# A two-block transformer tower on one core: the experts' first layer as 128 inputs and two row tiles of 64, and parameters loaded during attentions

## The chip, the cores and the metric

The kernel runs on one core of one Trainium2 chip. The metric is the device time of one execution in microseconds, taken as the median of several executions. Everything is computed in fp32, except where the kernel itself splits a number into bfloat16 pieces. Engines are named as the profile names them: PE (TensorE matmul), PEld (its weight loads), DVE (VectorE), ACT (ScalarE), POOL (GpSimd), SP (SyncE), and a q behind a name is that engine's sequencer (SPq issues most DMA transfers).

## The reference, cut to what matters

The input is 4 x 512 token numbers. N is 2048 tokens, C = 192 channels, 12 heads.

```python
h = tok_ref(x)                        # table rows of 768, W1, gelu, W2 -> 192 channels
h = h + mix_attn(layernorm(h))        # keys go through a 192-part Gaussian mixture (logsumexp)
# ffn block
x1 = layernorm(h) * ln1_w + ln1_b ... # causal attention, then 8 experts, top 2, with capacity
h  = h + ffn(layernorm(h))
h  = h + diff_attn(layernorm(h))      # 24 half heads, softmax_1 - lambda * softmax_2, head rms, subln
h  = h + moe(layernorm(h))            # 16 experts, top 4
# an expert, ffn block:  F = 768
a = gelu(xb @ fc_w[e] + fc_b[e]);            out = a @ pj_w[e] + pj_b[e]
# an expert, last block: 768 columns, glu and linear parts of 384
hid = t @ mlp1_w[e].T + mlp1_b[e]
a = g * sigmoid(1.702 * g) * (l + 1.0), g = min(hid[::2], 7), l = clip(hid[1::2], -7, 7)
out = a @ mlp2_w[e].T + mlp2_b[e]
```

Each attention projects q, k and v (192 x 192 each), takes scores over 512 keys, a softmax and a weighted sum of values, and ends with a 192 x 192 output projection. The mixture's tables are an exponential of logvar, a product with the means and a log softmax of the coefficients. Lambda is the exponential of one dot product of two vectors minus that of another, plus a constant.

## The kernel before, in words

The program is a chain of blocks. Between two blocks all engines meet, so a block starts when the last engine of the block before it is done, and inside a block each engine runs its own list of instructions, tied to the others by semaphores. In order of time: `embed`; `normalise` n0; `project_qkv` p0; `mixture_tables`; `mixture_keys` (the longest stage, 1196 us); `attend` a0; `project_out` o0; n2, p1, a1 (causal), o1; n3, the router, the token lists, `experts` m0 (40 tiles of 128 tokens), `combine`; `attention_lambda`; n4, p2, a2 (24 half heads), `head_rms`, o2; n6, the router, the lists, `experts` m1 (80 tiles), `combine`, and the store of the output. h, the sum of the residual path, stays in SBUF except during `mixture_keys`.

`project_qkv` starts with six or seven loads of weights and biases on SP and PE waits for all of them. `normalise` with an affine part loads gain and shift at its start. `project_out` loads bo and the four parts of Wo, which POOL has cleared before; DVE adds the bias to the residual in one instruction (L1357), and PE fills two PSUM slots in turn, which DVE empties. `mixture_tables` and `attention_lambda` are blocks that only load and compute small tables.

`attend` works in units of one group of four heads over one sequence of 512 (a1 skips masked parts). In one unit PE makes scores twice, once for the row maxima (L1043, reduced by DVE) and once transposed (L1064), which ACT turns into exponentials (L1125); PE multiplies these with the values and a column of ones (L1080). Behind a unit, the row maxima of the next one go back into the query tile (L1138 copies them out of PSUM, L1131 sends them), and the sums of exponentials go to a tile of their own by four small transfers (L1147), from which reciprocals are made and sent back (L1157). Before, ACT's queue issues these transfers, between its exponentials. Chunks of q and k (one for the first units, three are held) are loaded by SP, six transfers each, as soon as the last exponentials' scores of the unit that held the buffer are done.

`mixture_keys` squares, on ACT and POOL, keys against 192 mixture parts, and takes maxima on DVE, exponentials on ACT and sums on PE. Its pairs of tiles go round a ring of `OWN + 4` buffers, of which the last ones are lent from h and vals, which must have been spilled to DRAM before they are written.

`experts` goes over tiles of 128 tokens of one expert. POOL gathers a tile's rows from DRAM (L1727, two buffers) and scatters the result with an add (L1736). SP loads the expert's first-layer weights for the tile (L1713, and its bias as one row, L1714) into a ring of four. PE turns the rows (L1755), runs the first layer with the weights as the stationary side and 128 tokens as the moving one (L1770), and, one tile behind, the second layer (L1779). The 192 inputs are contracted as two parts of 96; the second has a 97th row of ones, against which the bias stands. Each fp32 matmul of the code is two instructions in the trace, so the 12 matmuls of a tile's first layer are 24 there. ACT makes the gelu in m0 as one activation over 768 columns; in m1, DVE clips the two halves out of PSUM (L1828, L1829), ACT takes the sigmoid and DVE multiplies (L1833, L1838). DVE also moves the turned rows out of PSUM (L1816), ACT the result (L1868).

## Time and profile before

| | us |
|---|---|
| median of 3 runs | 3147.59 (3145.33 to 3152.56) |
| the profiled execution, its own time | 3155.17 |
| its span | 3153.4 |
| embed to p0 | 0 to 141.6 |
| mixture tables | 141.6 to 153.7 |
| mixture keys | 153.7 to 1349.4 |
| a0, o0 | 1349.7 to 1576.4 |
| n2, p1, a1, o1 | 1577.8 to 1856.2 |
| n3, router, lists, experts m0, combine | 1856.5 to 2158 |
| lambda | 2159.7 to 2167.2 |
| n4, p2, a2, head rms, o2 | 2167.2 to 2689.4 |
| n6, router, lists, experts m1, combine, store | 2690.5 to 3153 |

Because of the blocks the span is a sum of stages, and each stage has its own limit: ACT in the mixture keys, PE and ACT in the attentions, PE in the experts, the arrival of weights at the start of most small blocks. Over the span PE is busy 82%, DVE 68%, ACT 57% and POOL 50%; those shares say little about any one stage.

### The profile page before, as it was taken

To read this page: it belongs to the slowest core of one execution; us is meant where nothing else is said; L and a number is where in the kernel's file an instruction comes from. 1 tells how busy PE (TensorE), PEld (TensorE's weight loads), DVE (VectorE), ACT (ScalarE), POOL (GpSimd) and SP (SyncE) were. 2 spreads that over 40 slices of the span, in tenths; PEclk is the share of its full clock that TensorE was granted. 3 is DMA by queue.
4 is the path that set the end of the run, shared out by engine and by line. 5 is a ranking of instruction groups with operands and counts; after the bars stand their busy time and mean duration, and the time that the engine had idled before them with its cause. 6 is when DMAs were issued, how large, how long until landed. Compare 5 with 4: busy or idle time off the path is not lost. (4 is left out here: it accounts for less than half of the span.)

```text
span 3153.4 us, 36985 instructions
## 1 busy us (share of the span) xinstructions
PE 2596.3 (82%) x11736; PEld 1420.9 (45%) x11737; DVE 2152.7 (68%) x2846; ACT 1801.4 (57%) x2246; POOL 1575.5 (50%) x980
## 2 busy tenths in 40 slices
PE   7649999999998999878668856995699996469996
PEld 4323333333433333312334455992222222369996
DVE  2599999999999999367466533115777744666665
ACT  0399999999999999546334511222276660012221
POOL 2179999999999999500010002541001111036664
PEclk9779999999999999979877967996699986579997
DMA  2320000000000000142023124662422100259984
GB/s 91 113 71 0 0 1 0 10 1 0 0 1 10 0 1 0 41 96 58 5 78 75 44 87 108 153 126 78 111 48 48 33 3 4 82 132 199 200 198 123
DMA packets 111044, 191.58 MB, mean 61 GB/s; under 512 B 29514, under 2 KB 84616, under 8 KB 108800
## 3 DMA queue, kind: packets, MB, share of 16 engines
q1 hardware_dynamic: 81108, 159.20, 18.9%
q0 software_dynamic: 24320, 27.78, 5.0%
q10 hardware_dynamic: 5484, 2.96, 0.4%
q8 instruction: 68, 1.11, 0.2%
q14 instruction: 64, 0.52, 0.1%
HBM read 147.79 MB, written 43.45 MB: 61 GB/s over the span
## 5 line engine op out<-in xcount | busy, mean ns | idle before, releaser
L810 PE MATMUL mk_total<-mk_buf,ident 128*128 128x512 f32 x1856 | 823.1, 599 | 119.7 <-ACT mk_buf L679 90.7
L810 PEld LDWEIGHTS mk_total<-mk_buf,ident 128*128 128x128 f32 x1856 | 348.0, 191 | 589.6 <-issue 381.9
L787 POOL TENSOR_TENSOR mk_buf<-mk_buf,mk_neg_max 128x2048 f32<-128x2048 f32 x135 | 612.3, 4560 | 0.0
L728 DVE SCALAR_TENSOR_TENSOR mk_lowest<-mk_buf,tab,mk_lowest 128x1024 f32<-128x1024 f32 x425 | 546.7, 1286 | 46.0 <-ACT mk_buf L673 12.1
L1183 DVE TENSOR_REDUCE a_top<-a_slot 128x2 f32<-128x1024 f32 (+3 forms) x384 | 419.8, 1121 | 148.7 <-PE a_slot L1043 101.4
L1125 ACT ACTIVATE a_pt<-a_score 128x512 f32<-128x512 f32 (+3 forms) x768 | 374.8, 563 | 185.0 <-PE a_ctx L1080 67.8
L673 ACT ACTIVATE mk_buf<-keys,tab 128x1024 f32<-128x1024 f32 x388 | 458.2, 1234 | 1.9 <-PEq L537 1.9
L1770 PE MATMUL m_e_hid<-m_e_xrT,m_e_w 96*128 96x128 f32 (+1 forms) x2880 | 348.8, 278 | 0.0
L1770 PEld LDWEIGHTS m_e_hid<-m_e_xrT,m_e_w 96*128 96x128 f32 (+1 forms) x2880 | 337.5, 193 | 6.9 <-issue 3.2
L683 ACT ACTIVATE mk_buf<-mk_buf,tab 128x1024 f32<-128x1024 f32 x270 | 294.5, 1142 | 9.0 <-POOL mk_buf L787 9.0
L1043 PE MATMUL a_slot<-a_ks,a_qs 72*128 72x512 bf16 (+4 forms) x768 | 243.1, 394 | 60.8 <-DMA a_ks<-k_pieces 42.9
L1064 PE MATMUL a_score<-a_qs,a_ks 75*128 75x512 bf16 (+4 forms) x768 | 247.4, 381 | 32.6 <-ACT a_pt L1125 30.4
L1012 POOL CAST a_top_all<-a_top 128x16 bf16<-128x16 f32 x48 | 9.4, 196 | 529.4 <-PE a_score L1064 325.4
L1736 POOL DMA_INDIRECT m_sums<-m_e_y,m_put x120 | 190.3, 1586 | 142.0 <-ACT m_e_y L1868 129.4
L734 DVE SCALAR_TENSOR_TENSOR mk_buf<-mk_buf,tab,mk_snap 128x1024 f32<-128x1024 f32 x194 | 239.0, 1275 | 0.7
L1080 PE MATMUL a_ctx<-a_pt,vals 128*32 128x512 f32 (+3 forms) x1536 | 202.6, 600 | 18.9 <-ACT a_pt L1125 10.1
L1814 DVE TENSOR_TENSOR m_e_picked<-m_e_xr,m_hot 128x16 f32<-128x16 f32 (+1 forms) x120 | 20.7, 173 | 283.2 <-PE m_e_xt_ps L1755 283.2
L1856 ACT ACTIVATE m_e_gate<-m_e_glu 128x384 f32<-128x384 f32 x80 | 41.8, 523 | 257.9 <-DVE m_e_glu L1828 257.9
L679 ACT ACTIVATE mk_buf<-mk_buf 128x2048 f32<-128x2048 f32 x97 | 184.6, 1903 | 5.3 <-DVE mk_buf L734 5.3
L1779 PE MATMUL m_e_y_ps<-m_w,m_e_act_sb 128*128 x960 | 176.5, 327 | 2.3 <-DVE m_e_act_sb L1838 1.4
L1043 PEld LDWEIGHTS a_slot<-a_ks,a_qs 96*128 96x128 bf16 (+1 forms) x768 | 66.0, 102 | 223.9 <-issue 141.3
L1727 POOL DMA_INDIRECT m_e_xr<-m_x_rows,m_get x120 | 118.3, 985 | 90.1 <-DVE m_e_xrT L1816 87.8
(329 smaller groups left out, 3707.4 us busy)
## 6 DMA issues: line engine op xcount, KB each, us to landing
m_e_w<-in_moe_w SPq DMA_DIRECT2D x120, 576.0 KB
a_ks<-k_pieces SPq DMA_DIRECT2D x144, 64.0 KB, 2.7
a_qs<-q_pieces SPq DMA_DIRECT2D x132, 64.0 KB, 2.7
q_pieces<-p_piece SPq DMA_DIRECT2D x72, 96.0 KB, 1.9
a_ks<-k_pieces SPq DMA_DIRECT2D x36, 192.0 KB
a_qs<-q_pieces SPq DMA_DIRECT2D x33, 192.0 KB
m_sums<-mk_scaled SPq DMA_DIRECT2D x16, 384.0 KB, 4.8
k_pieces<-p_piece SPq DMA_DIRECT2D x64, 96.0 KB, 1.9
```

The lines of the kernel that those rows point to most:

```text
L673: nc.scalar.activation(pair(q)[:, u, :], keys[:, q // (C // 2), :], ACT.Square, scale=column(0, q, u), bias=column(1, q, u)).then_inc(squa ...
L683: nc.scalar.activation(pair(q)[:, u, :], pair(q)[:, u, :], ACT.Exp, scale=-1.0, bias=column(2, q, u)).then_inc(exped, 1)
L728: nc.vector.scalar_tensor_tensor(out=out, in0=pair(q)[:, j % 2, :], scalar=column(2, q, j % 2), in1=lowest[:] if j else snap[:], op0=ALU.s ...
L734: nc.vector.scalar_tensor_tensor(out=pair(q)[:, u, :], in0=pair(q)[:, u, :], scalar=column(2, q, u), in1=snap[:], op0=ALU.subtract, op1=AL ...
L787: nc.gpsimd.tensor_tensor(pair(q), pair(q), neg_max[:, (n - 1) % 2, :].unsqueeze(1).to_broadcast([P, 2, W]), ALU.subtract).then_inc(off_po ...
L810: mm = nc.tensor.matmul(total[n % 2][:, w:w + 512], k["ident"][:], pair(q)[:, u, w:w + 512], start=p == 0 and u == 0, stop=False)
L1043: mm = nc.tensor.matmul(slot[n % 2][:, a, 0:k_to(qt)], qs[0:K0, j % R, hh * S + qt * P:hh * S + (qt + 1) * P], ks[0:K0, j % R, hh * S:hh * ...
L1064: mm = nc.tensor.matmul(score[e % 3][:, lo:S], ks[0:K0 + 3, j % R, hh * S + kt * P:hh * S + (kt + 1) * P], qs[0:K0 + 3, j % R, hh * S + lo ...
L1080: mm = nc.tensor.matmul(ctx[VP * l:VP * l + VP, lo:S], vals[:, b * TPB + kt, (4 * c + l) * VP:(4 * c + l + 1) * VP], pt[:, unit % PT, l, l ...
L1125: nc.scalar.activation(pt[:, unit % PT, l, lo:S], score[e % 3][:, lo:S], ACT.Exp, scale=scale)\
L1183: nc.vector.tensor_reduce(top[:, t % 2, qt, l:l + 2], slot[n % 2][:, :, 0:k_to(qt)], axis=AX.X, op=ALU.max).then_inc(slot_free[n % 2], 1)
L1770: mm = nc.tensor.matmul(hid[par][:, o, f * P:(f + 1) * P], w1[0:rows, r, c, o * FH + f * P:o * FH + (f + 1) * P], xrT[0:rows, par, c, :], ...
```

## The change

**Parameters.** Weights, biases, gains and shifts get one set of tiles that live through the whole kernel (`par`). A block that needs them no longer loads them; they are loaded "ahead" by SP in an earlier block: those of p0 in `embed`, those of o0, p1 and n2 in a0, of o1, p2 and n3 in a1, of o2, n6 and the head norm in a2. **Tables.** The work of `mixture_tables` and `attention_lambda` is done in `embed`, with ACT's queue issuing the tables' loads. **mixture_keys** has a ring of 19 buffers rather than 20, and ACT and POOL wait for the spill before the first lent one.

```diff
+        par[name] = sb("par_" + name, [HC, 2, C], F32)
...
@@ -145,6 +166,11 @@
                 sp.dma_start(w2[:], d["tok_W2"]).then_inc(weights_in, 16)
                 sp.dma_start(b1[:], d["tok_b1"]).then_inc(weights_in, 16)
                 sp.dma_start(b2[:], d["tok_b2"].partition_broadcast(P)).then_inc(weights_in, 16)
+                for i in range(4):
+                    sp.dma_start(vecs[:, i, :], d["diff"]["lambdas"][i, :].partition_broadcast(P)).then_inc(vecs_in, 16)
+                for to, source in ahead:
+                    sp.dma_start(to, source).then_inc(ahead_in, 16)
+                sp.wait_ge(ahead_in, 16 * len(ahead))
...
-    OWN = 16
+    OWN = 15
...
-    LENT = 8
+    LENT = 3
```

**Attention.** SP issues what ACT's queue issued, in one list with the chunk loads, which are now spread over the steps g of the loop; the loads for later blocks stand behind the first three chunks.

```diff
+    def loads_at(g):
+
+        span = SLOTS * subs
+        j, i = divmod(g - LAG - 1, span)
+        j += R - 1
+        count = 2 * len(runs)
+        return [(j, n) for n in range(count) if n * span // count == i] if R <= j < CHUNKS else []
...
+                for j in range(R):
+                    sp.wait_ge(filled, j + 1)
+                    for dst, src in blocks(j):
+                        sp.dma_start(dst, src).then_inc(loaded[j], 16)
+                for to, source in ahead:
+                    sp.dma_start(to, source).then_inc(ahead_in, 16)
+                for g in range(G):
+                    if g and rows_at(g - 1) is not None:
+                        t = rows_at(g - 1)
+                        sp.wait_ge(taken, score_at["rows", t] + 1)
+                        heads_of = qs[K0:K0 + 3, (t // subs) % R, :].rearrange("i (l s t) -> i l s t", s=subs, t=S)
+                        sp.dma_start(heads_of[:, :, t % subs, :], top_rows[:]).then_inc(rows_in, 16)
+                    if g and copy_at(g - 1) is not None:
+                        t = copy_at(g - 1)
+                        b, u = divmod(t, U)
+                        sp.wait_ge(ctx_copied, t + 1)
+                        if b:
+                            sp.wait_ge(inverted, b)
+                        for j in range(4):
+                            sp.dma_start(sums[4 * (4 * u + j):4 * (4 * u + j + 1), :],
+                                         ctx_sb[VP * j + HD:VP * j + HD + 1, t % (2 * U), :].rearrange("p (i c) -> p i c", i=4))\
+                                .then_inc(sums_in, 16)
+                    if unfold_at(g) is not None:
+                        b = unfold_at(g)
+                        sp.wait_ge(recip_split, 4 * b + 4)
+                        if b:
+
+                            wait_slot_ready(sp, ring["spread", b - 1, NORMS - 1])
+                        for i in range(3):
+                            sp.dma_start(recip_rows[ROWS * i:ROWS * (i + 1), :].rearrange("r (i c) -> r i c", i=4),
+                                         recip_pieces[:, i, :]).then_inc(recip_in, 16)
+                    for j, i in loads_at(g):
+                        if i == 0:
+
+                            sp.wait_ge(scored, score_at["exp", subs * (j - R + 1) - 1, SLOTS - 1, 1] + 1)
+                        dst, src = list(blocks(j))[i]
+                        sp.dma_start(dst, src).then_inc(loaded[j % R], 16)
+                sp.wait_ge(ahead_in, 16 * len(ahead))
```

**project_out.** The bias is added by POOL in four quarters, and there are four PSUM slots.

```diff
+                for q in range(4):
+                    part = slice(q * QT, (q + 1) * QT)
+                    nc.gpsimd.tensor_tensor(base[:, part, :], resid[:, part, :], bo[:].unsqueeze(1).to_broadcast([P, QT, C]), ALU.add)\
+                        .then_inc(based, 1)
...
-                    if t >= 2:
-                        pe.wait_ge(added, t - 1)
+                    if t >= 4:
+                        pe.wait_ge(added, t - 3)
```

**Experts.** The first 128 of the 192 inputs are contracted by matmuls of 128 rows. The last 64 are contracted by matmuls of 64 rows, which stand in rows 0 to 63 of the array for the first half of the columns (o = 0) and in rows 64 to 127 for the second (o = 1); the gathered row is 256 floats wide plus the shares (272 or 264 in all), with the last 64 inputs twice. The two halves' outputs are in different PSUM banks. The bias stands in 6 more columns of the weight tile and is added by ACT and, in m1, by ACT and DVE, as an operand per partition. One transfer loads a tile's weights (4632 bytes for each of 128 partitions; before, 6144 for each of 96, and the bias), and it waits for the activation, not for the matmuls, of the tile that held the buffer. The loops are unrolled by four tiles.

```diff
-                                rows = HC + c
-                                mm = nc.tensor.matmul(hid[par][:, o, f * P:(f + 1) * P],
-                                                      w1[0:rows, r, c, o * FH + f * P:o * FH + (f + 1) * P],
-                                                      xrT[0:rows, par, c, :], start=c == 0, stop=c == 1)
+                            nc.tensor.matmul(hid[par][:, o, f * P:(f + 1) * P], w1[:, r, o * FH + f * P:o * FH + (f + 1) * P],
+                                             xrT[:, par, 0, :], start=f == 0, stop=False)
+                    for f in range(FH // P):
+                        for o in range(2):
+                            rows = slice(o * HALF, (o + 1) * HALF)
+                            mm = nc.tensor.matmul(hid[par][:, o, f * P:(f + 1) * P], w1[rows, r, F + f * P:F + (f + 1) * P],
+                                                  xrT[rows, par, 1, :], start=False, stop=f == FH // P - 1)
...
-                        sp.wait_ge(hid_ready, i - 3)
+                        sp.wait_ge(act_ready, i - 3)
...
+                            for o in range(2):
+                                last = nc.scalar.activation(act_sb[:, par, o * FH + f * P:o * FH + (f + 1) * P],
+                                                            hid[par][:, o, f * P:(f + 1) * P], ACT.Gelu, bias=bias(r, o, f))
```

On PE in `experts`, for the first two tiles (m_e_hid is the first layer's output, m_e_xt_ps the turned rows; matmuls of the code are counted here, each of which is two instructions of the trace), there stood before:

```order
L1755 MATMUL m_e_xt_ps<-ident,m_e_xr 96x128 x4
L1770 MATMUL m_e_hid<-m_e_xrT,m_e_w 128x128 x24
L1755 MATMUL m_e_xt_ps<-ident,m_e_xr 96x128 x2
```

and now:

```order
L1723 MATMUL m_e_xt_ps<-ident,m_e_xr 128x128 x4
L1735 MATMUL m_e_hid<-m_e_xrT,m_e_w 128x128 x6
L1740 MATMUL m_e_hid<-m_e_xrT,m_e_w 128x128 x6
L1735 MATMUL m_e_hid<-m_e_xrT,m_e_w 128x128 x6
L1740 MATMUL m_e_hid<-m_e_xrT,m_e_w 128x128 x6
L1723 MATMUL m_e_xt_ps<-ident,m_e_xr 128x128 x2
```

A tile had 12 matmuls of 96 or 97 rows; it has 6 of 128 rows (L1735) and 6 of 64 rows (L1740), as many as before, and the array changes from 128 rows to two tiles of 64 and back once in each.

On SP in a1, behind the last of the first chunks' loads, the queue is now:

```order
L978 DMA a_ks<-k_pieces 16x2048
L980 DMA par_wo<-in_ffn_Wo 16x3x192 x4
L980 DMA par_bo<-in_ffn_bo 128x192
L980 DMA par_wq<-in_diff_Wq 96x384
L980 DMA par_wk<-in_diff_Wk 96x384
L980 DMA par_wv<-in_diff_Wv 96x384
L980 DMA par_bq<-in_diff_bq 96x2
L980 DMA par_bk<-in_diff_bk 96x2
L980 DMA par_bv<-in_diff_bv 128x192
L980 DMA par_gain<-in_ffn_ln_w 128x192
L980 DMA par_shift<-in_ffn_ln_b 128x192
L986 DMA a_qs<-a_top_rows 3x4x512 x2
```

The first transfer of row maxima (L986) stands behind 13 loads for later blocks on one queue. Before, ACT's own queue had it (L1131), between the first activations:

```order
L1138 ACTIVATE a_top_rows<-a_score 12x512
L1131 DMA a_qs<-a_top_rows 3x4x512
L1125 ACT_TABLE_LOAD
L1125 ACTIVATE a_pt<-a_score 128x512 x10
L1138 ACTIVATE a_top_rows<-a_score 12x512
L1125 ACTIVATE a_pt<-a_score 128x512 x2
L1131 DMA a_qs<-a_top_rows 3x4x512
L1125 ACTIVATE a_pt<-a_score 128x512 x6
L1169 ACTIVATE a_ctx_sb<-a_ctx 128x512
L1125 ACTIVATE a_pt<-a_score 128x512 x2
L1147 DMA a_sums<-a_ctx_sb 4x1x128 x4
```

These rows are a0's; ACT now keeps its activations alone, and its four transfers of sums (L1147) behind each unit are SP's.

## Rows read from the trace of the kernel before

**Rows 1.** Windows; columns as its second line says, x is a count.

```profile
core 0: us, PE busy (x) PEld busy (x) DVE busy (x) ACT busy (x) POOL busy (x), PEclk, DMA share, GB/s
141.70:153.70 12.00, 0.00 (x0) 0.00 (x0) 2.01 (x7) 3.76 (x7) 0.02 (x1) 0.53 0.31 100
...
2159.70:2167.20 7.50, 0.00 (x0) 0.00 (x0) 0.66 (x4) 1.49 (x3) 0.00 (x0) 0.50 0.04 3
```

**Rows 2.** Timeline of p1 and p2 at their start: start, length, instruction, [idle before, releaser].

```profile
1601.35 0.34 SPq L397 DMA_DIRECT2D p_wq<-in_ffn_Wq  x1
1607.54 2.02 PE L445 MATMUL p_slot<-x1nT,p_wq 96*96 96x512 f32 x2 [7.07 <-DMA p_bv<-in_ffn_bv]
...
2182.33 1.17 PE L445 MATMUL p_slot<-x3T,p_wq 96*96 96x512 f32 x1 [6.59 <-DMA p_bv<-in_diff_bv]
```

**Rows 3.** Timeline of n3, DVE.

```profile
1860.99 0.75 DVE L296 SCALAR_TENSOR_TENSOR m_x<-x,n_mv,n_gain_bc 128x192 f32<-128x192 f32 x2 [2.56 <-DMA n_shift_bc<-in_ffn_ln_b]
```

**Rows 4.** Timeline of o0 at its start.

```profile
1552.68 0.36 SPq L1344 DMA_DIRECT2D o_bo<-in_mix_bo  x1
...
1556.86 4.53 PE L1376 MATMUL o_slot<-o_wo,yT 128*128 128x192 f32 x13 [5.88 <-DMA o_wo<-in_mix_Wo]
```

**Rows 5.** Groups of POOL in n2: line, shapes, count, busy, mean ns.

```profile
L326 POOL TENSOR_TENSOR x1n<-x1n,n_shift_bc 128x768 f32<-128x768 f32 x4 | 7.3, 1835 | 37.6 <-DVE x1n L315 37.6
```

**Rows 6.** Windows of 40 us in m0 and m1.

```profile
2000.00:2040.00 40.00, 40.00 (x314) 40.00 (x313) 5.08 (x27) 10.61 (x17) 20.96 (x18) 1.00 0.70 153
2950.00:2990.00 40.00, 40.00 (x327) 39.01 (x326) 26.84 (x71) 8.79 (x22) 25.97 (x21) 1.00 0.90 200
```

**Rows 7.** Timeline of PE in m0.

```profile
2040.75 2.84 PE L1770 MATMUL m_e_hid<-m_e_xrT,m_e_w 96*128 96x128 f32 x24
2043.43 0.38 PE L1755 MATMUL m_e_xt_ps<-ident,m_e_xr 128*96 128x128 f32 x2
...
2045.60 2.84 PE L1770 MATMUL m_e_hid<-m_e_xrT,m_e_w 96*128 96x128 f32 x24
```

**Rows 8.** Timeline of PE in p0, start by start; 96*64 is rows times columns of the array.

```profile
125.44 0.59 PE L438 MATMUL p_slot<-xT,p_wk 96*128 96x512 f32 x1
125.97 0.64 PE L441 MATMUL p_slot<-xT,p_wk 96*64 96x512 f32 x1
...
126.45 0.59 PE L441 MATMUL p_slot<-xT,p_wk 96*64 96x512 f32 x1
...
129.08 0.59 PE L450 MATMUL p_slot<-xT,p_wk 96*64 96x512 f32 x1
129.60 0.43 PE L435 MATMUL p_slot<-p_wv,xT 96*128 96x192 f32 x1
```

**Rows 9.** Timeline of PE in m1.

```profile
2953.08 2.94 PE L1770 MATMUL m_e_hid<-m_e_xrT,m_e_w 96*128 96x128 f32 x24
2955.85 0.39 PE L1755 MATMUL m_e_xt_ps<-ident,m_e_xr 128*96 128x128 f32 x2
...
2957.05 0.39 PE L1770 MATMUL m_e_hid<-m_e_xrT,m_e_w 96*128 96x128 f32 x2
```

**Rows 10.** Timeline of POOL in m1.

```profile
2949.24 0.99 POOL L1727 DMA_INDIRECT m_e_xr<-m_x_rows,m_get  x1 [0.35 <-DVE m_e_xrT L1816]
...
2955.30 1.59 POOL L1736 DMA_INDIRECT m_sums<-m_e_y,m_put  x1 [0.30 <-issue]
```

**Rows 11.** Timeline of one unit of a0, behind its exponentials.

```profile
1447.35 1.82 ACTq L1147 DMA_DIRECT2D a_sums<-a_ctx_sb  x3
1449.27 1.08 ACT L1125 ACTIVATE a_pt<-a_score 128x512 f32<-128x512 f32 x2 [1.77 <-PE a_ctx L1080]
1449.93 0.39 PE L1064 MATMUL a_score<-a_qs,a_ks 99*128 99x512 bf16 x1 [0.46 <-ACT a_pt L1125]
```

**Rows 12.** Timeline of the start of a1.

```profile
1669.69 0.78 ACTq L1131 DMA_DIRECT2D a_qs<-a_top_rows  x1
1672.24 0.42 SPq L973 DMA_DIRECT2D a_ks<-k_pieces  x1
1673.53 0.58 PE L1064 MATMUL a_score<-a_qs,a_ks 99*128 99x512 bf16 x1 [0.70 <-DMA a_qs<-a_top_rows]
```

**Rows 13.** Windows: 850 us of the mixture keys.

```profile
200.00:1050.00 850.00, 784.78 (x1783) 333.27 (x1782) 804.52 (x649) 847.31 (x719) 839.96 (x297) 1.00 0.01 2
```

**Rows 14.** DMA issues: KB each, median us from issue to landing.

```profile
m_e_xr<-m_x_rows,m_get POOLq DMA_INDIRECT x120, 4.8
```

More of the change, by code:

```diff
@@ L73, in build_constants @@
     k = {}
+    par = k["par"] = {}
+    for name in ("wq", "wk", "wv"):
+        par[name] = sb("par_" + name, [HC, 2, C], F32)
+    for name, shape in (("bq", [HC, 2]), ("bk", [HC, 2]), ("bkp", [P, 2]), ("bv", [P, C]), ("wo", [P, NC4, C]), ("bo", [P, C]),
+                        ("gain", [P, C]), ("shift", [P, C]), ("subln", [P, 1]), ("neg_lambda", [P, 1])):
+        par[name] = sb("par_" + name, shape, F32)
     k["ident"] = sb("ident", [P, P], F32)
@@ L85, in _ @@
         def _(pool):
+            for name in ("wo", "subln"):
+                nc.gpsimd.memset(par[name][:], 0.0)
             for name, value in (("ident", 0.0), ("identb", 0.0), ("before", 1.0), ("ones", 1.0), ("mask_qk", 0.0),
@@ L111, in build_constants, with embed @@
     return k
-def embed(nc, k, sem, d, h):
+def embed(nc, k, sem, d, h, tab, neg_lambda, ahead):
     FK = FRONT // P
@@ L428, in _ @@
             def _(pe):
-                pe.wait_ge(weights_in, 16 * (7 if keys is not None else 6))
                 for n, (what, c, b) in enumerate(items):
@@ L462, in lowest @@
                         .then_inc(lo_ready, 1)
-                dve.wait_ge(weights_in, 16 * (7 if keys is not None else 6))
                 for n, (what, c, b) in enumerate(items):
@@ L1268, in head_rms @@
         with nc.Block() as block:
-            @block.sync
-            def _(sp):
-                sp.wait_ge(cleared, 1)
-                for j in range(4):
-                    sp.dma_start(weight[VP * j:VP * j + HD, :], d["subln"]).then_inc(weight_in, 16)
             @block.gpsimd
@@ L1698, in steady @@
         def steady(eng, body):
-            body(1, 1)
-            body(2, 0)
-            with eng.Fori(1, (tiles - 2) // 2) as p:
-                body(2 * p + 1, 1)
-                body(2 * p + 2, 0)
+            for i in range(1, 4):
+                body(i, i)
+            with eng.Fori(1, tiles // 4 - 1) as p:
+                for r in range(4):
+                    body(4 * p + r, r)
+            for i in range(tiles - 4, tiles - 1):
+                body(i, i % 4)
         with nc.Block() as block:
@@ L1869, in _, with body @@
                 activate(0, 0)
-                activate(1, 1)
-                move_y(0, 0, 0)
-                activate(2, 0)
-                move_y(1, 1, 0)
-                with act.Fori(1, (tiles - 2) // 2) as p:
-                    activate(2 * p + 1, 1)
-                    move_y(2 * p, 0, p)
-                    activate(2 * p + 2, 0)
-                    move_y(2 * p + 1, 1, p)
+                def body(i, r, half):
+                    activate(i, r)
+                    move_y(i - 1, 1 - r % 2, half)
+                for i in range(1, 4):
+                    body(i, i, (i - 1) // 2)
+                with act.Fori(1, tiles // 4 - 1) as p:
+                    for r in range(4):
+                        body(4 * p + r, r, 2 * p + (r - 1) // 2)
+                for i in range(tiles - 4, tiles - 1):
+                    body(i, i % 4, (i - 1) // 2)
                 last = tiles - 1
-                activate(last, 1)
+                activate(last, 3)
                 move_y(last - 1, 0, (last - 1) // 2)
```

373 lines of the change are left out of this document (156 added, 217 removed).

## The prediction, made before the changed kernel ran

> **What bounds the kernel now.** I read the page first for the stages, then windows over single stages, and then timelines at the start of each block. Because of the meeting between blocks, a saving in a stage counts in full if it is on that stage's own limit, and nothing elsewhere makes up for a loss. Five limits bear on this change.
>
> In the experts the windows show PE busy 40.00 of 40 us in both stages, at a granted clock of 1.00, and the weight loads as busy as the matmuls (40.00 and 39.01) [rows 6]: no wait ends last there, PE's own list does. A tile's period in m0 is 2045.60 - 2040.75 = 4.85 us, of which the first layer takes 2043.43 - 2040.75 = 2.68, or 0.112 for each of its 24 instructions [rows 7]. In m1 the period is 3.97 [rows 9]. Next to PE there stands POOL, whose gather of 0.99 and scatter of 1.59, with two gaps of 0.3, make 3.2 us a tile [rows 10]. DMA is at 0.70 and 0.90 of its share.
>
> In the table blocks PE has nothing for 12.0 and 7.5 us [rows 1]. At the start of p1, PE's first matmul comes 6.2 us after the block's first instruction and was released by a load of weights; in p2 the same wait is 0.5 shorter [rows 2]. In n3 DVE waits 2.56 us for the shift [rows 3], in o0 PE starts 4.2 us late, for Wo [rows 4]. The mixture keys are bound by ACT, busy 847.3 of 850 us [rows 13]. In the attentions PE and ACT wait for each other: behind each unit ACT's queue issues four transfers, three of them take 1.82 us, ACT's next exponential stood idle for 1.77 and PE waited for it 0.46 [rows 11].
>
> **The change part by part.**
>
> *Tables and lambda.* Both blocks go: -12.0 and -7.5 [rows 1]. Their work goes to embed, on ACT and DVE ahead of the first rows. I put +1.3 there (seven transfers, a few small operations, and two memsets in the constants); nothing shows it directly, so I bound it between 0, since ACT has no other work then, and +4, two waits for a load like that of n3 [rows 3].
>
> *Weights ahead.* p1 -6.2, p2 and p0 -5.7 each, -17.6 [rows 2]. n3 gives its 2.6 [rows 3]; n2 and n6, where less was waited for, I put at 0.9 each: -4.4. The loads that are moved into embed end long before p0; those in attentions are priced below, where they stand in a queue.
>
> *project_out.* -4.2, three times [rows 4]. The bias on DVE was one instruction ahead of its first addition; on POOL it is four quarters, as big as the additions of n2 at 1.84 us each [rows 5]. PE starts at once, fills four slots, and DVE needs the first quarter 2 us in: hidden, and the next ones come faster (1.84 for four tiles) than PE makes tiles (the first 13 of a stage's 96 instructions, 6 to a tile, took 4.53 [rows 4]). Four slots for two take away small waits of PE, some 0.8 a stage. Sum: -15. If POOL's cover were gone, each block would lose 1.8.
>
> *Experts.* A tile's first layer had 24 instructions of 0.112. The 128-row part has 12: 1.34. The rest has 12 too, in two row tiles. No row of this trace shows row tiles. If the two run at the same time, it is 6 x 0.112 = 0.67; if they take turns, 1.34. The nearest rows are the column tiles in p0: the pairs of half-width matmuls come every 126.45 - 125.97 = 0.48 for the first and 0.43 after it, as long as one matmul alone, so pairs run side by side. Entering them cost 125.97 - 125.44 = 0.53 rather than 0.43, leaving them 129.60 - 129.08 = 0.52 [rows 8]. So a change of the array's shape costs 0.10 in, 0.05 on the first pair, and 0.09 out; with 128 columns in place of 512 a weight load is as long as a matmul, so a load that can't be started early is 0.11, and I charge 0.10 for it in place of the 0.05. The row part is then 0.67 + 0.10 + 0.10 + 0.09 and a little for the next load, 1.00. A tile's first layer is 2.34 for 2.68: -0.34, and for 120 tiles -41. A memset ahead of the first gather goes: -1.
>
> The Trainium skill, in "TensorEngine Tiling (Array Packing)", section "Key Properties", says that the array has to drain when its tiling mode is switched, and that different tiles can load weights and multiply at the same time. The first half speaks against this change, which switches twice a tile; the rows of p0 agree with it, with the 0.10 and 0.09 above. Going by the second half alone, without a price for the drain, the sum would be that of the first rival.
>
> What stands beside this: ACT's bias in m0 makes six small activations of one, at most some 1 us more, in 4.5 us of period. In m1 DVE and ACT get some 0.5 us more each; DVE was busy 26.84 of 40 and ACT 8.79 [rows 6], and act_sb has most of a period of slack. POOL's 3.2 stays below 3.63. The gather has from its issue to the turning of its rows 2955.85 - 2949.24 = 6.6 us [rows 10, 9], which falls to 5.9; its median landing over all tiles is 4.8 [rows 14]. That is near, and a rival.
>
> *Attentions.* PE gets back 0.46 to 0.8 a unit (its wait, and the time by which ACT was behind); I take 0.6. There are 12 units in a0 and in a1, 23 transfers' worth in a2: -7, -7, -14, and -1 in each at the end. Against it: SP's queue in a1 is done with the first chunks at 1672.24 + 0.42, and now has 13 loads ahead of the first transfer of row maxima, at 0.46 each (0.42 and a gap), 6.0 us: it is issued at 1678.7, where ACT issued it at 1669.69, and PE waited for it even so [rows 12]. That is +9.0 for a1, the same reading gives +6 for a0, and nothing for a2, where twelve half heads a sequence make the first maxima late enough for 10 loads to be issued. In the loop the chunk loads, the transfers of rows and sums and the reciprocals are one list, each waiting for the one ahead of it: in a1, whose units are short, I expect the last pieces of a chunk about 1 us late for 8 chunks, +8, and in a0 and a1 the three reciprocal transfers ahead of pieces, +5 each. Sums: a0 +3, a1 +15, a2 -15, together +3, between -20 (nothing of the loop's lateness, and 0.8 a unit) and +25.
>
> *Mixture keys.* One buffer fewer, and a wait for the spill on ACT ahead of the fourth pair. ACT has 2.7 us idle in 850, POOL 10 [rows 13]: if POOL is held it has room. I take +0.5, between 0 and, should ACT wait for a buffer 0.1 in each of 24 groups, +3.
>
> Sum: -12.0 - 7.5 + 1.3 - 17.6 - 4.4 - 15 - 41 - 1 + 3 + 0.5 = -93.7. The profiled execution took 3155.2 (its span 3153.4, 1.8 us outside); it would take 3061.5. The median of the runs is 3147.6, 7.6 below that one; against it I predict 3147.6 - 93.7 = 3054, and give 3055.
>
> **The rivals.**
>
> *Row tiles overlap without a price for the switch* (0.15). The row part is 0.67, a tile -0.67, 120 tiles -80 for -41: 3015. For it: the pairs of p0 ran side by side. Against it: they paid to enter and to leave.
>
> *Row tiles take turns* (0.18). Each load and matmul takes its 0.112 in one line, 1.34, and the switches of 0.3 to 0.4 come on top: +0.35 a tile, +42 for -41. 3137. For it: nothing shows two loads that feed different rows at once, and PEld is as full as PE. Against it: p0's pairs.
>
> *The gather becomes the bound of m1* (0.12). If under m1's traffic of 200 GB/s [rows 6] a gather lands after 6.5 us rather than 4.8, then the period stays near 3.9 and m1's 27 us are lost: 3081.
>
> *SP's queue becomes the critical one in the attentions* (0.10): each transfer of rows waits behind loads that wait for PE. At the upper bound above, +22 to the forecast: 3076.
>
> *Slower: in row tiles neither weight load nor matmul overlaps with anything* (0.05). Each of the 12 instructions pays its load and itself, 12 x 0.22 = 2.7, and the switches 0.3: 3.0 for 1.34, +1.66 a tile, +199 for 120. The other terms give -52, so 3295. It decides from 52 / 120 = 0.43 us a tile on.
>
> **How the numbers follow.** The forecast has 0.38, from 3035 to 3075 by the bounds of the attentions (-23 to +22) and of the row part (0.93 to 1.1 us, -8 to +12). 0.02 is left for what I don't see. The range 3008 to 3130 takes in the forecast, the first, third and fourth rival and the near side of the second. A measurement can tell about 0.2%, 6 us, from no change. Faster by more than that is 0.90 (part of the second rival, at 3137 against a bound of 3141, is not), within it 0.05, slower 0.05.
>
> **What would show it.** In the changed trace: the mixture keys start 12 us earlier beyond the other savings, and in p, o and n stages the first matmul comes within 1 us of the block's start, with no release by a load. In m0 a period of 4.5, in m1 of 3.6, PE busy all along, and the row pairs (L1740) starting two at a time, a pair every 0.112; periods of 4.2 and 3.3 are the first rival, of 5.2 and 4.3 the second. A wait of PE for m_e_xr in m1 is the third. In a1, PE waits some 9 us for the first maxima, and a2 is 15 us shorter. The prediction is wrong above all if the row part isn't near 1.0 us: each 0.1 there is 12 us.

## The result and the profile after

The changed kernel takes 3068.6 us (median of 4 runs, 3068.1 to 3069.3), the kernel before 3149.7 on the same chip (4 runs): -81.0 us, a ratio of 0.9744 with a 95% interval of 0.9727 to 0.9761. The profiled executions are 3155.2 and 3069.3, their spans 3153.4 and 3067.5, a difference of 85.9; the one before stands 5.5 above its median and the one after 0.6, which is why the traces differ by 4.9 more than the medians. The prediction had -93.7 and 3055, in a range of 3008 to 3130.

Since all engines meet between blocks, the two traces can be laid side by side stage by stage. Each stage here runs from its first instruction to the first of the next one, read from the timelines, and the third column is the term of the prediction.

| stage | before | after | change | predicted |
|---|---|---|---|---|
| constants and embed | 84.6 | 92.1 | +7.5 | +1.3 |
| mixture tables, lambda | 19.5 | 0 | -19.5 | -19.5 |
| p0, p1, p2 | 151.3 | 130.9 | -20.4 | -17.6 |
| mixture keys | 1196.0 | 1207.0 | +11.0 | +0.5 |
| a0 | 203.0 | 207.8 | +4.8 | +3 |
| a1 | 182.0 | 189.8 | +7.8 | +15 |
| a2 | 387.4 | 365.3 | -22.1 | -15 |
| o0, o1, o2 | 73.2 | 60.3 | -13.0 | -15 |
| n0 to n6 | 80.1 | 76.0 | -4.1 | -4.4 |
| experts m0 | 216.6 | 203.6 | -13.0 | -14.6 |
| experts m1 | 335.0 | 306.7 | -28.3 | -27.2 |
| combine m0 | 24.1 | 27.3 | +3.3 | 0 |
| the rest | | | +0.1 | 0 |

The experts first, in timelines of PE, m0 and then m1 (start, length, instruction):

```profile
1992.34 1.50 PE L1735 MATMUL m_e_hid<-m_e_xrT,m_e_w 128*128 128x128 f32 x12
1993.77 0.94 PE L1740 MATMUL m_e_hid<-m_e_xrT,m_e_w 64*128 64x128 f32 x12
1994.64 0.44 PE L1723 MATMUL m_e_xt_ps<-ident,m_e_xr 128*128 128x128 f32 x2
1994.92 2.12 PE L1748 MATMUL m_e_y_ps<-m_w,m_e_act_sb 128*128 x12
1996.87 1.50 PE L1735 MATMUL m_e_hid<-m_e_xrT,m_e_w 128*128 128x128 f32 x12
...
2884.62 1.52 PE L1735 MATMUL m_e_hid<-m_e_xrT,m_e_w 128*128 128x128 f32 x12
2886.07 0.94 PE L1740 MATMUL m_e_hid<-m_e_xrT,m_e_w 64*128 64x128 f32 x12
...
2888.19 1.50 PE L1735 MATMUL m_e_hid<-m_e_xrT,m_e_w 128*128 128x128 f32 x12
```

Against [rows 7] the period is 4.53 rather than 4.85. The 128-row part, start to start, takes 1.43 for its 12 instructions (1.34 and 0.09 for the way in), the row part 0.87, so 2.30 together where the prediction had 2.34 and the kernel before 2.68. In m1 the period is 3.57 for 3.97 [rows 9].

The weights are there when the projections start (timeline of p1, against [rows 2]: no release by a load, and PE's first matmul within 0.1 us of the block's first instruction):

```profile
1597.49 5.22 POOL L466 MEMSET vals<- 128x6144 f32 x1 [2.89 <-POOLq L323]
1597.53 1.99 PE L488 MATMUL p_slot<-x1nT,par_wq 96*96 96x512 f32 x2 [0.94 <-PEq L323]
```

The two large misses are at the front. Timeline of embed; the transfer of token numbers and seven loads of tables were issued from 4.90 on:

```profile
8.43 1.15 POOL L183 DMA_INDIRECT rows<-in_tok_embed,ids  x1 [3.85 <-DMA ids<-in_ids]
...
15.18 0.35 DVE L255 TENSOR_REDUCE mt_top<-mt_mix 128x1 f32<-128x192 f32 x1 [10.15 <-DMA mt_mean<-in_mix_mean]
...
18.73 5.22 PE L212 MATMUL tp<-ident,rows 128*128 128x128 f32 x24 [18.73 <-DMA rows<-in_tok_embed,ids]
```

The gather is issued 8.43 us in and its rows are there at 18.73, 10.3 us later; before, it was issued at 6.46 and PE started at 11.18, 4.7 us later. And the waits of POOL within the mixture keys (instruction, releaser: us in total, times, longest):

```profile
POOL mk_buf L762 <- PE mk_total L804: 9.9, 13, 1.7
POOL vals L762 <- PE mk_total L804: 6.0, 3, 5.6
POOL mk_drop L777 <- DVE mk_neg_max L720: 5.0, 7, 2.0
POOL h L762 <- PE mk_total L804: 3.9, 1, 3.9
```

Before, the first two of these groups were 0.8 and 0.2 us and the last was absent. These are waits for PE to release a buffer of the ring; the 5.6 and the 3.9 come once each, some 385 us apart, behind the end of a block of keys. ACT, which bounds this stage, waits for POOL 24 us after both, 3.4 and 1.7 us, and again 22 us later, 2.0 us each. In 850 us of the stage it is busy 837.1 us where it was busy 847.3 [rows 13] (same columns):

```profile
186.00:1036.00 850.00, 777.13 (x1760) 328.58 (x1759) 794.72 (x641) 837.11 (x710) 827.40 (x295) 1.00 0.01 2
```

In a1 the waits of PE are:

```profile
PE a_slot L1080 <- DMA a_ks<-k_pieces: 22.2, 9, 7.8
...
PE a_score L1101 <- DMA a_qs<-a_top_rows: 10.5, 3, 9.2
```

The 9.2 is the first transfer of row maxima behind the 13 parameter loads; 22.2 less the first 7.8, which was there before, is 14.4 us of waiting for chunks, in 8 of them. In a2, whose unit took 13.03 to 13.05 us, a unit now takes 12.30.

### The profile page after: what moved, and what is told of

Read it like the earlier page. It is cut to its first block and busy times, and to the rows that moved or that the text cites. A ratio compares the mean times of both kernels' runs of the same rounds, so it can differ in the third digit from the quotient of the medians.

```text
span 3067.5 us, 37055 instructions
## 1 busy us (share of the span) xinstructions
PE 2536.7 (83%) x11736; PEld 1354.1 (44%) x11737; DVE 2154.8 (70%) x3002; ACT 1903.9 (62%) x2685; POOL 1603.9 (52%) x989
## 5 line engine op out<-in xcount | busy, mean ns | idle before, releaser
L804 PE MATMUL mk_total<-mk_buf,ident 128*128 128x512 f32 x1824 | 809.0, 598 | 108.5 <-ACT mk_buf L671 79.8
L804 PEld LDWEIGHTS mk_total<-mk_buf,ident 128*128 128x128 f32 x1824 | 341.1, 190 | 571.5 <-issue 377.1
L720 DVE SCALAR_TENSOR_TENSOR mk_lowest<-mk_buf,tab,mk_lowest 128x1024 f32<-128x1024 f32 x418 | 537.8, 1287 | 48.8 <-ACT mk_buf L665 15.3
L665 ACT ACTIVATE mk_buf<-keys,tab 128x1024 f32<-128x1024 f32 x382 | 449.9, 1228 | 18.6 <-PEq L439 18.6
L1101 PE MATMUL a_score<-a_qs,a_ks 75*128 75x512 bf16 (+4 forms) x768 | 230.3, 373 | 23.2 <-DMA a_qs<-a_top_rows 17.8
L726 DVE SCALAR_TENSOR_TENSOR mk_buf<-mk_buf,tab,mk_snap 128x1024 f32<-128x1024 f32 x188 | 231.5, 1274 | 0.7
L1696 POOL DMA_INDIRECT m_e_xr<-m_x_rows,m_get x120 | 126.4, 1053 | 187.8 <-POOLq L1557 121.0
L1117 PE MATMUL a_ctx<-a_pt,vals 128*32 128x512 f32 (+3 forms) x1536 | 200.3, 594 | 17.8 <-ACT a_pt L1162 8.6
L1735 PE MATMUL m_e_hid<-m_e_xrT,m_e_w 128*128 128x128 f32 x1440 | 184.4, 278 | 0.0
L804 PE MATMUL mk_total<-vals,ident 128*128 128x512 f32 x360 | 163.0, 602 | 18.0 <-ACT vals L671 11.1
L1735 PEld LDWEIGHTS m_e_hid<-m_e_xrT,m_e_w 128*128 128x128 f32 x1440 | 174.8, 194 | 3.7 <-issue 0.2
```

What stands on the lines that cost most here:

```text
L665: nc.scalar.activation(pair(q)[:, u, :], keys[:, q // (C // 2), :], ACT.Square, scale=column(0, q, u), bias=column(1, q, u)).then_inc(squa ...
L720: nc.vector.scalar_tensor_tensor(out=out, in0=pair(q)[:, j % 2, :], scalar=column(2, q, j % 2), in1=lowest[:] if j else snap[:], op0=ALU.s ...
L726: nc.vector.scalar_tensor_tensor(out=pair(q)[:, u, :], in0=pair(q)[:, u, :], scalar=column(2, q, u), in1=snap[:], op0=ALU.subtract, op1=AL ...
L804: mm = nc.tensor.matmul(total[n % 2][:, w:w + 512], k["ident"][:], pair(q)[:, u, w:w + 512], start=p == 0 and u == 0, stop=False)
L1101: mm = nc.tensor.matmul(score[e % 3][:, lo:S], ks[0:K0 + 3, j % R, hh * S + kt * P:hh * S + (kt + 1) * P], qs[0:K0 + 3, j % R, hh * S + lo ...
L1117: mm = nc.tensor.matmul(ctx[VP * l:VP * l + VP, lo:S], vals[:, b * TPB + kt, (4 * c + l) * VP:(4 * c + l + 1) * VP], pt[:, unit % PT, l, l ...
```

## The experiments

The stage lengths below are read as in the table above. All kernels but the third start from the changed one, and a difference without another name is against its 3068.6. Experiments 1 to 9 are one execution each. A total of one execution says little below some 10 us, since the kernel before, executed beside them and the later ones, took 3132.5 to 3158.3; the stages say more, most of which repeat within 1 us where the code is the same. The exceptions are embed (87.8 to 90.9), m1's experts (306.4 to 308.9), a1 and a2: with the changed kernel's attention, in experiments 1, 2, 4, 7 and 8, a1 took 186.6 to 193.2 and a2 361.1 to 365.6, and a0 207.0 to 207.9.

**1. Both row halves in the same rows.**

```diff
-                            rows = slice(o * HALF, (o + 1) * HALF)
+                            rows = slice(0, HALF)
```

> The changed kernel with both halves' 64-row matmuls in rows 0 to 63 of the array, where they can't run side by side (the second half of the columns is so computed with the first half's weights for the last 64 inputs). Theory: the two row tiles run at the same time, so 12 instructions of a tile that took 6 x 0.112 now take 12 x 0.112: 0.67 us more for each of 120 tiles, m0 period 4.52 to 5.2, m1 3.55 to 4.2, total +80. Rival: the row part is shorter because a 64-row matmul or its weight load is itself cheaper; then nothing changes, within 5 us.

Measured 3155.7, +87 us, 84 of it in the two expert stages. Timeline of PE in m0:

```profile
2000.69 1.50 PE L1735 MATMUL m_e_hid<-m_e_xrT,m_e_w 128*128 128x128 f32 x12
2002.12 1.60 PE L1740 MATMUL m_e_hid<-m_e_xrT,m_e_w 64*128 64x128 f32 x12
2003.65 0.44 PE L1723 MATMUL m_e_xt_ps<-ident,m_e_xr 128*128 128x128 f32 x2
```

The row part takes 1.53 instead of 0.87, 0.66 more where 6 x 0.112 = 0.67 was expected. So the two tiles do run at the same time, weight loads and all, and a 64-row matmul is no cheaper than a 128-row one.

**2. Three changes of shape in and out for one.**

```diff
+                    for f in range(FH // P):
+                        for o in range(2):
+                            nc.tensor.matmul(hid[par][:, o, ...], w1[:, r, ...], xrT[:, par, 0, :], ...)
+                        for o in range(2):
+                            rows = slice(o * HALF, (o + 1) * HALF)
+                            mm = nc.tensor.matmul(hid[par][:, o, ...], w1[rows, r, ...], xrT[rows, par, 1, :], ...)
```

> The changed kernel with the first layer in another order: for each of three column groups two 128-row matmuls and then the pair of 64-row ones, so that the array's shape changes 6 times a tile rather than 2. Theory: a way in and out costs 0.29 us (2.30 us of the first layer against 12 x 0.112 + 6 x 0.112 = 2.02), two more of them 0.58 a tile, +70 in all. Rival: the 0.29 is not from the switch but stands once a tile for another reason (the first load after a wait); then within 10 us of the changed kernel.

Measured 3166.0, +97 us rather than +70. Timeline of PE in m0:

```profile
2002.66 0.61 PE L1735 MATMUL m_e_hid<-m_e_xrT,m_e_w 128*128 128x128 f32 x4
2003.20 0.49 PE L1739 MATMUL m_e_hid<-m_e_xrT,m_e_w 64*128 64x128 f32 x4
2003.62 0.71 PE L1735 MATMUL m_e_hid<-m_e_xrT,m_e_w 128*128 128x128 f32 x4
2004.26 0.49 PE L1739 MATMUL m_e_hid<-m_e_xrT,m_e_w 64*128 64x128 f32 x4
```

A stretch of 4 and 4 takes 1.06 (2003.20 to 2004.26), of which 4 x 0.112 + 2 x 0.112 = 0.67 is multiplying: a way in and out costs 0.39, more than the 0.29 that I had split off. Paid once a tile, that would be over half of the 0.67 that the overlap gives; paid three times it is more than all of it, and a tile's period here is 5.31 us, longer than before the change.

**3. The kernel before with a ring of 19.**

```diff
-    OWN = 16
+    OWN = 15
...
-    LENT = 8
+    LENT = 3
```

> The kernel before with the ring of the mixture keys at 19 buffers in place of 20, nothing else. Theory: the 11 us that the changed kernel's mixture keys are longer (1207.0 against 1196.0) come from the ring, at the two places where one block of keys ends, so the stage takes 1207 here too and the kernel is 11 us slower. Rival: they come from the wait for the spill, which the table block had covered; then the stage stays at 1196.

Measured 3164.7 against 3154.1 for the kernel before, +10.6. The mixture keys take 1206.8 us for 1196.0, with the spill's wait where it was. Waits of POOL in them:

```profile
POOL mk_buf L768 <- PE mk_total L810: 8.7, 12, 1.7
POOL vals L768 <- PE mk_total L810: 6.1, 3, 5.6
```

**4. A ring of 20 over the parameters' tiles.** They are cut out of one tile, and its first 2048 words are the sixteenth own buffer.

```diff
+        spare = k["par_all"][:, 0:2 * W].rearrange("p (u w) -> p u w", u=2)
...
+                return buf[:, s - 4] if s - 4 < OWN - 1 else spare
...
-    OWN = 15
+    OWN = 16
```

> The changed kernel with 20 buffers in the ring: the parameters' tiles, dead during the mixture keys, serve as the sixteenth own buffer, and a block of its own clears Wo's rows afterwards (about 1 us). Theory: the stage goes from 1207 back to 1196, total -10. Rival (the spill's wait, or the shorter way to the stage): stays at 1207, total +1.

Measured 3054.9, -13.7. The mixture keys are at 1196.5 again, -10.4, and the block that clears Wo costs 0.9. POOL's waits:

```profile
POOL mk_buf L768 <- PE mk_total L810: 0.8, 1, 0.8
POOL vals L768 <- PE mk_total L810: 0.2, 1, 0.2
```

Some 3 us of the rest is the second combine, which took 23.0 us rather than 26.2 here; it is told below with the clock. With the third experiment this settles the 11 us: the ring, from both sides, and not the spill. (`LENT`, the place of the first lent buffer, follows from the ring's length, so it changes with it.)

**5. Loads for later blocks spread over the loop.**

```diff
-                for to, source in ahead:
-                    sp.dma_start(to, source).then_inc(ahead_in, 16)
+                later = list(ahead)
...
+                    if later and g % 8 == 0 and g >= 8:
+                        for to, source in (later.pop(0) for _ in range(min(2, len(later)))):
+                            sp.dma_start(to, source).then_inc(ahead_in, 16)
```

> The changed kernel with the 13 (a2: 10) loads for later blocks taken from behind the first chunks and issued two at a time, once a unit, in the loop of SP. Theory: they delayed the first transfer of row maxima; PE's waits for it of 6.4 us in a0 and 9.2 in a1 go down to about 1, total -14, a2 the same. Rival: PE would wait there anyway for DVE's maxima or the chunks; then under 3 us. A third: the loads now delay chunks, a1 gets longer.

Measured 3062.4, -6.2, in one run. The mechanism is there and the gain isn't: PE's wait for the first maxima fell from 6.4 to 1.6 in a0 and from 9.2 to 4.7 in a1, and the first unit, counted from one copy of row maxima to the next, from 20.4 to 16.3 us (in a1 from 20.8 to 16.8), but a0 as a whole gained 0.8 and a1 2.8. Another 3.3 us of the total are the second combine, whose code is the same. Windows over the same 25 us of a0, here and in the changed kernel (last columns: granted clock, DMA share, GB/s):

```profile
1425.00:1450.00 25.00, 22.55 (x92) 5.82 (x91) 14.25 (x13) 12.58 (x24) 0.83 (x4) 0.73 0.20 54
```

```profile
1425.00:1450.00 25.00, 21.45 (x111) 6.16 (x109) 17.23 (x16) 15.28 (x29) 2.24 (x8) 0.93 0.19 54
```

The fifth unit took 20.5 us here and 17.8 there: over the 25 us the granted clock was 0.73 rather than 0.93, and 92 matmuls were run for 111. What decides when it falls I can't tell from these runs. The gain of a2, 3.6, came from its first two units (17.5 to 16.4 and 14.8 to 12.3 us), and it can't be put down to this edit: in experiment 2, with the changed kernel's attention, the same two took 15.5 and 12.3 and a2 361.1. The gains of a0 and a1 lie within what the same code gives too, so no stage shows a gain from this edit, of the 14 us that were expected.

**6. A chunk's loads together, ahead of the row maxima.**

```diff
-        return [(j, n) for n in range(count) if n * span // count == i] if R <= j < CHUNKS else []
+        return [(j, n) for n in range(count) if n * 4 // count == i] if R <= j < CHUNKS else []
```

> As the kernel with the loads for later blocks in the loop, and all 12 loads of a chunk stand ahead of the unit's wait for the row maxima in SP's list. Theory: the last six were late because they stood behind that wait, and PE's waits for a_ks in a1 (9 of them, 14 us beyond the first) and a0 (4 us) go: -15 to -18 against the kernel without this. Rival: the transfer of row maxima is now late by the 5.5 us that 12 issues take, and PE waits for a_qs instead: no gain, or slower.

Measured 3108.9, +46 against the fifth. The rival came out: the waits for chunks behind the first went in a0 and a1, and a0 fell to 203.1 (-3.9), but in a1, 197.6 (+10.6), and above all in a2, 402.8 (+41), PE waits for row maxima (24.4 us in a1). Waits of PE in a2, where the changed kernel had no such group over 1 us:

```profile
PE a_score L1104 <- DMA a_qs<-a_top_rows: 15.6, 8, 2.3
```

15.6 us of waiting made 41 us of stage; the ninth shows the clock's part in that.

**7. Embed's parameter loads later.**

```diff
+                sp.wait_ge(rows_moved, TPB)
                 for to, source in ahead:
```

> The changed kernel with the seven parameter loads of embed issued only after the first batch's rows are turned. embed took 7.0 us longer than before; its first gather landed 10.3 us after issue rather than 4.7. Theory: the gather shares the DMA engines with all the loads issued beside it; parameters are 0.53 MB of some 1.1 MB that are new, so about half, 3 us, comes back. Rival: the order of the queues decides (DVE waits for the tables ahead of its first copy), and nothing comes back.

Measured 3072.4, +3.7, one run. embed took 87.2 for 88.0: the parameters alone are at most 0.8 of the 7, not half. The other 4 us are a1 (+2.5) and m1 (+1.5), whose code is the same; a1's part lies within what it varies by.

**8. All of embed's new loads later**, and the arithmetic after the second and third batch.

```diff
+                sp.wait_ge(rows_moved, 2)
                 for i in range(4):
...
+                act_.wait_ge(rows_moved, 2)
                 act_.dma_start(mix[:], d["mix_coef"].partition_broadcast(P)).then_inc(table_in, 16)
```

> The changed kernel with the parameter, lambda and table loads of embed issued after the first two row tiles are turned, and their arithmetic after the second batch. Theory: embed goes back from 88.0 us to 81.5, total -6.5. Rival: the new work costs as much later in the stage, where PE bounds it: within 2 us.

Measured 3061.6, -7.1; embed 81.6 for 88.0. Timeline of its start:

```profile
6.79 1.15 POOL L184 DMA_INDIRECT rows<-in_tok_embed,ids  x1 [2.22 <-DMA ids<-in_ids]
...
12.28 5.33 PE L213 MATMUL tp<-ident,rows 128*128 128x128 f32 x24 [12.28 <-DMA rows<-in_tok_embed,ids]
```

Token numbers and rows are back early: POOL's first gather starts 1.9 us after the issue of the token numbers, where it took 3.5 in the changed kernel, and its rows are there 5.5 us later rather than 10.3. Since the parameters alone gave almost nothing back, it was above all the eleven transfers of tables and lambda's vectors, issued beside the first ones, that had made both late; the two were not tried apart. Their arithmetic costs nothing later in the stage.

**9. Row maxima on ACT's queue again**, on top of the sixth.

```diff
-                        sp.dma_start(heads_of[:, :, t % subs, :], top_rows[:]).then_inc(rows_in, 16)
+                        act.dma_start(heads_of[:, :, t % subs, :], top_rows[:]).then_inc(rows_in, 16)
```

> As the kernel with all 12 loads of a chunk ahead of the row maxima in SP's list, but the one transfer of row maxima a unit is ACT's again; sums and reciprocals stay SP's. Theory: what is late there is the transfer of rows behind 12 issues (5.5 us); on its own queue it is not, so a0 stays near 203, a1 falls from 197.6 to about 175 (nothing late, a gain of 0.7 a unit over the 182.0 of before), a2 from 402.8 back to 361 to 366, total near 3045. Rival: ACT's queue pays for the rows as it did for the sums, 0.7 a unit; then a0, a1 and a2 come out 9, 9 and 16 us worse than that.

Measured 3079.7. The total was expected near 3045. a0 is 194.4 and a1 175.8, better than in any kernel so far, so ACT doesn't pay for the rows. But a2 stays at 399.5: there it is not the queue. PE waits for row maxima nine times, 17.8 us, with ACT's queue, as it did eight times, 15.6 us, with SP's. Timelines of SPq, ACTq and PE in a2, and then two windows behind the wait (the columns from PE busy to granted clock, DMA share, GB/s):

```profile
2274.97 0.36 SPq L1005 DMA_DIRECT2D a_ks<-k_pieces  x1
...
2276.97 0.71 ACTq L1166 DMA_DIRECT2D a_qs<-a_top_rows  x1
...
2282.14 1.04 PE L1099 MATMUL a_score<-a_qs,a_ks 75*128 75x512 bf16 x2 [1.78 <-DMA a_qs<-a_top_rows]
```

```profile
2279.60:2282.10 2.50, 0.76 (x4) 0.14 (x2) 2.28 (x2) 1.09 (x2) 0.00 (x0) 0.97 0.41 80
2282.10:2286.00 3.90, 3.87 (x13) 0.77 (x14) 0.00 (x0) 1.68 (x3) 0.00 (x0) 0.50 0.00 0
2286.00:2290.00 4.00, 4.00 (x15) 0.81 (x12) 2.45 (x2) 2.17 (x4) 0.83 (x4) 0.50 0.02 6
```

The transfer of rows, 12 KB, is issued 2 us behind six loads of 192 KB and is there 5.2 us after its issue. PE waits 1.8 us for it, and the granted clock, 0.97 over the wait, is 0.50, the lower of its two levels, for these 8 us and 2 more, at which the same matmuls take twice as long. In the kernel before, the six loads were issued at 2296.58 to 2298.54 and the next rows at 2306.55, 8 us apart. This unit takes 18.4 us for 12.30: a wait of 1.8 us costs 6. It isn't so each time. Of the eight waits behind a2's first unit, six stand in units with a fall of the clock, which take 15.7 to 22.6 us; in the other two, of 2.1 us each, the clock stayed at 1.00 and the unit took 14.4, the wait and no more. All nine together, 17.8 us, made 38 us of stage against experiment 11.

**10. All repairs**: the ninth, the fourth and the eighth together.

> The last one with the ring of 20 over the parameters' tiles (-10) and embed's loads later (-6.5). If the three are independent, as stages with a meeting between them should be, 3045 - 16 = 3029; if the rows on ACT's queue cost what the rival says, 3063.

Measured 3059.1 (5 runs, 3055.4 to 3061.7), a ratio of 0.9700, interval 0.9687 to 0.9714, to before. The repairs do what they did alone (mixture keys with the block that clears Wo 1197.1, embed 81.0, a0 197.3, a1 177.3), and a2, 395.4, spoils the sum.

**11. The order chosen by attention**: the changed kernel's for a2, the ninth's for a0 and a1.

```diff
-        return [(j, n) for n in range(count) if n * 4 // count == i] if R <= j < CHUNKS else []
+        return [(j, n) for n in range(count) if n * (4 if subs == 1 else span) // count == i] if R <= j < CHUNKS else []
```

> The kernel with all repairs, except that the third attention keeps the changed kernel's order: rows of maxima on SP and a chunk's loads spread over the unit; the first two have the rows on ACT's queue and a chunk's loads together. Theory: in the third attention the rows' transfer, issued 2.0 us behind six loads of 192 KB, landed 5.2 us later, PE waited 1.8 us nine times, and each wait was followed by some 8 us at the lower clock; spread, it takes 362 us again for 395 to 400. a0 194 to 197, a1 176 to 177, mixture keys 1197, embed 81: total 3059 - 34 = 3025, between 3018 and 3030. Rival: the third attention is long for its later loads of parameters or the phase in which the clock is; then it stays over 390 and the total near 3059.

Measured 3024.3 (6 runs, 3016.1 to 3030.4), a ratio of 0.9600, interval 0.9572 to 0.9627. a2 is 361.7, a0 194.7, a1 174.9. In a2 no wait for row maxima over 1 us is left. Two things differ there from the tenth, the spread loads and the queue of the rows; the fifth and the sixth, which differ in the spread alone (361.7 and 402.8), show that it is the spread. This beats both kernels, 44 us of it beyond the change.

## Why the prediction was right, point by point

*Experts, -42 predicted, -41.3 measured.* The step from column tiles to row tiles held: tiles run side by side (experiment 1), and a change of shape costs about what p0's rows gave [rows 8]. The parts were a little off and made up for each other: a way in and out is 0.39 in a row of them (experiment 2), and 0.09 + 0.20 within the first layer, and a little on the turning behind it (0.28 us for 0.22), in the changed kernel, where I had charged 0.33 with the next load. The first two rivals fall with experiment 1 and the period. The third, the gather, did not bind, but POOL came nearer to PE's period than the 3.2 us a tile that I left it at: see below. The slower rival had nothing to it: the row part takes 0.87 us, not 3.0. ACT got some 0.9 us a tile more in m1 rather than 0.5 (it is busy 19 of 40 us), which cost nothing.

*Tables, lambda, weights, -41.5 predicted for them with the n blocks, -44.0 measured.* The blocks and the waits went as read. p0 gave 8.7 rather than 5.7, because the clock came up earlier: windows of p0, before and after,

```profile
102.00:118.00 16.00, 15.91 (x30) 5.97 (x31) 9.32 (x17) 7.20 (x12) 0.18 (x1) 0.80 0.27 76
```

```profile
103.40:119.00 15.60, 15.54 (x37) 6.12 (x38) 12.62 (x20) 8.48 (x14) 5.81 (x2) 1.00 0.29 80
```

with 30 matmuls at 0.80 and 37 at 1.00. The reason is argued, not shown: PE no longer stands idle for 6.5 us ahead of it.

*The step that failed first: "I put +1.3 there ... nothing shows it directly".* I looked for ACT's and DVE's free time in embed, and bounded it by two waits of +4, and not for what the new transfers would do to those on which the first gather hangs. It cost 7.5, of which 0.5 are the memsets ahead of it, and 6.4 come back when the loads are issued later (experiment 8). The row that would have warned me was in the trace of the kernel before, a window at its start, where the DMA share is 0.95 while PE, until 11.18, waits for the first rows:

```profile
9.00:13.00 4.00, 1.82 (x9) 1.68 (x10) 0.19 (x1) 0.00 (x0) 2.90 (x4) 1.00 0.95 316
```

*The second: mixture keys, "I take +0.5".* POOL's 10 us of idle time in 850 is no slack against a shorter ring. The ring has to carry the engines over the end of a block of keys, where PE and ACT do the logarithm's work; with one buffer fewer POOL waits there for PE, 5.6 and 3.9 us, and ACT gets its operands late. It was 10.8 us in the kernel before alone (experiment 3). I took the mean of 850 us that hold this twice for a bound on a single place. The cut was forced by the memory of the parameters' tiles: they cost 11 of the 44 us that they brought, until they share their memory (experiment 4).

*project_out, -15 predicted, -13.0 measured.* The wait for Wo, 4.2 in each, is gone: PE's first matmul in o0 comes at once. The 0.8 that I added for four PSUM slots had no row behind it, and it wasn't there: PE had no wait for a slot over 0.2 us before, and the stages gave 4.3 each.

*Attentions, +3 predicted, -9.5 measured.* The terms against the change were of the right place and size: 6.4 and 9.2 of first waits (6 and 9.0 predicted), 14.4 for chunks in a1 (13 predicted, with the reciprocals). What I undersized was the gain: 0.74 us a unit at full clock (13.04 to 12.30) in place of 0.6, with 47 units some 7 us, and at the stages' ends, from the last copy of row maxima on, 7.1 us in all (4.7 in a2) in place of 3. The last 2 us are no term of their own. The clock moves single units by more than these gains: the twentieth interval of a2 was 19.0 us at a mean clock of 0.73 and is 15.9 at 0.90, the eighth of a0 went from 15.7 at 1.00 to 19.7 at 0.74. The repair of the first waits did not bring their size back (experiment 5).

*combine of m0, +3.3, not foreseen.* Same code, same data, in windows before and after:

```profile
2140.00:2150.00 10.00, 6.47 (x29) 5.96 (x28) 7.32 (x12) 0.00 (x0) 2.78 (x2) 0.64 0.78 232
```

```profile
2118.00:2128.00 10.00, 9.73 (x31) 9.22 (x29) 4.06 (x8) 0.00 (x0) 2.73 (x2) 0.50 0.71 229
```

The granted clock rose within the stage before and stays at the lower level, 0.50, now; the second combine took 26.2 in both and 23.0 in experiment 4. In experiment 2 the first combine took 24.0 with the same code, so it isn't this change as such. A stage this short comes out at either level, 3.3 us apart, and no run here shows what tips it.

*The sum.* On the traces it was 7.8 off, 93.7 for 85.9. Embed (6.2), the mixture keys (10.5), the first combine (3.3), project_out (2.0) and small ones came out 23 us worse, the attentions (12.5) and the projections (2.8) 15 us better. The other 4.9 of the 12.7 against the medians are the two profiled executions' distance from theirs. So the mechanism of the main term is shown, and that the total came within 13 us is in part luck: misses of 23 and 15 us stood against each other.

## What to carry to other kernels

When transfers are moved ahead of time, ask not only whether the engine that issues them is free but which small transfer everything waits for: 12 KB behind 1.2 MB cost more than all the issuing, and the order that was right for the first two attentions was wrong for the third. A ring's length is set by its worst place, so judge a cut there and not by mean idle time; and memory taken for good elsewhere can be the ring's again in the stage where it is dead. Two row tiles halved the time of matmuls of 64 rows, less a price of 0.3 to 0.4 us for each way in and out, so gather the small contractions behind one another.

## What the runs showed of the hardware that I had not expected

A short wait of PE at full clock can cost three times its length: 1.8 us idle, then 10 us at a granted clock of 0.50, for a unit of 18.4 us rather than 12.30; other waits of 2.1 us cost only themselves (experiment 9). A saved wait of 4 us can be taken back by a fall of the clock later (experiment 5). In m1 POOL has come nearer to being the bound. Its gathers take 1.09 us of POOL on average, and 0.98 in m0 (groups of m1 and m0 in the changed kernel: count, busy, mean ns of one):

```profile
L1696 POOL DMA_INDIRECT m_e_xr<-m_x_rows,m_get x80 | 87.0, 1088 | 113.5 <-POOLq L1557 77.5 <-issue 19.5 <-DVE m_e_xrT L1784 13.1
L1696 POOL DMA_INDIRECT m_e_xr<-m_x_rows,m_get x40 | 39.4, 984 | 74.4 <-POOLq L1557 43.5 <-DVE m_e_xrT L1784 30.6 <-issue 0.3
```

It is not the length of the row. In m0 rows grew from 800 to 1056 bytes and the mean stayed at 0.98, and embed's gathers of rows of 3072 bytes take 0.97. In m1, with rows of 1088 bytes rather than 832, the single gathers differ: the 20 that don't run beside DVE's multiplication at L1810 take 0.95 to 1.05 us, the 60 that do 0.98 to 1.35, 1.12 in the middle. No experiment shows that the one makes the other, and before the change three gathers ran beside the same multiplication at 0.99. With a scatter of 1.59 and two gaps of 0.3 that is, as an estimate, 3.3 us a tile on POOL, and up to 3.5 where the gather takes 1.30, against PE's period of 3.57. From 2780 on PE is still busy for 39.7 to 40.0 of every 40 us, so it is PE that binds, with little left before POOL does.
